# Softplus in a four-layer Mamba tower: the last term added by VectorE instead of TensorE, and the transposes of u issued ahead of the C rows

## The chip, the cores and the metric

One Trainium2 chip, eight NeuronCores (two dies of four). Each core runs the same program on its own four images (64 tokens of 192 features) with all the weights; the cores do not talk to each other. The metric is the device time in microseconds (us) of the slowest core for one execution.

## The reference, cut to what matters

Patches are embedded into 192 features, four Mamba layers follow, then a LayerNorm, a mixture of eight experts with top-2 routing, and another LayerNorm. All is float32. The part of a layer that this case is about:

```python
dbl = jnp.einsum('bti,ei->bte', xc, xpw)
dt, Bs, Cs = jnp.split(dbl, [DT_RANK, DT_RANK + D_STATE], axis=-1)
dt = jax.nn.softplus(jnp.einsum('btr,dr->btd', dt, dtw) + dtb)
dA = jnp.exp(jnp.einsum('btd,dn->btdn', dt, A))
dBu = (dt * xc)[..., None] * Bs[:, :, None, :]
# h = dA_t * h + dBu_t ; y_t = sum over the 16 states of h * C_t
```

## The kernel before

Every tensor of a layer lies as 128 channels on the partitions, three such chunks (C = 3), and 64 tokens in the free dimension, so one whole tensor of the inner width is 128x192. The 16 states are worked in eight units of two states (128x384 each). Each engine has its own instruction queue, written out by hand, and semaphores tie them together; the order within a layer is given by four lists (`PE_ORDER`, `ACT_ORDER`, `DVE_ORDER`, `POOL_ORDER`).

**The softplus.** softplus(v) is computed as max(v, 0) + ln(1 + z) with z = exp(-|v|). TensorE writes v/2 into the PSUM tile `dt_in` (in bank `psX2`, named psX in the trace; L409). ScalarE takes its absolute value (`xabs`, L693), z (`zexp`, L695) and ln(1 + z) (`lnw`, L697). TensorE adds `xabs` and `lnw` onto `dt_in` by matmuls with the identity (L422, L425). VectorE makes `wm1` = (1 + z) - 1 (L853) and `rest` = z - wm1 (L855), which is what the rounding of 1 + z dropped; TensorE adds that too (L427, with the semaphore `sum_mm`). VectorE then writes `dt` = max(z/2, dt_in) (L857).

**What waits for dt.** VectorE multiplies u = dt * xc (L966) and then the first two units of dBu (steps B0, B1, L867); ScalarE exponentiates the decays of unit 0 straight from dt (step D0, six instructions, L706); GpSimd multiplies dt by the decay rates for five other units (steps A, L1101). The scans of the eight units (L879, L884), one after another on VectorE, come next: units 0, 1, 3, 2, 5, 4, 6, 7.

**The B and C rows.** GpSimd splits the B and C projections into bf16 parts (`BCs`, five operations, the last is L1084, semaphore `bc_lo`). TensorE then spreads the rows over the partitions by matmuls: 4 for B (`B_rows`, into psB) and 16 for C (`C_rows`, into psC), both L460. VectorE reads the B rows in steps B0 and B1; ScalarE copies the C rows to SBUF (`Cb`, L722) after D0, the uT copy (L717) and two more decays (L712).

**The other six units of dBu** come from TensorE (`outer_pair`, steps P0, P1, P2, L454), from the transposed u: `u_transposes` (12 matmuls, L437) writes psO, ScalarE copies it to `uT` (L717). Ahead of P0 TensorE also starts the y accumulation (`y_skip`, L477) and adds one block of zeros (L542), work that changes no value. A few such zero matmuls (L537, L542) stand where TensorE would else be idle.

**The end of a layer.** TensorE sums the states (`y_sum`, L489), VectorE gates (L908), TensorE projects (L499), and the norm leads to the next layer.

Of the kernel before, what the change touches and what calls it, by code (L numbers as in the profile page):

```python
# [93 lines left out]
def tower_program(nc, patches, tok_w, tok_b, in_w, xp_w, dt_w, out_w, lngb, gtok, smalls, a_log,  # L94
# [4 lines left out]
    ALU = mybir.AluOpType  # L99
# [3 lines left out]
    with ctx:  # L103
        def sb(name, shape, dt=fp32):
            return ctx.enter_context(nc.sbuf_tensor(name, shape, dt))
# [4 lines left out]
        def sem(name):  # L110
            return ctx.enter_context(nc.semaphore(name))

        ident = sb("ident", [128, 128])
# [46 lines left out]
        zexp = sb("zexp", [128, C, NTOK])  # L161
        lnw = sb("lnw", [128, C, NTOK])
        wm1 = sb("wm1", [128, C, NTOK])
        rest = sb("rest", [128, C, NTOK])
        dt = sb("dt", [128, C, NTOK])
# [61 lines left out]
        dt_in = psX2[:, 0:C * PAD].rearrange("p (c n) -> p c n", c=C)[:, :, 0:NTOK]  # L227
# [46 lines left out]
        wm1_done, rest_done, lnw_done = sem("wm1_done"), sem("rest_done"), sem("lnw_done")  # L274
        sum_mm, dt_done, u_done = sem("sum_mm"), sem("dt_done"), sem("u_done")
# [29 lines left out]
        with nc.Block() as block:  # L305
# [49 lines left out]
            def _(pe):  # L355
# [20 lines left out]
                def in_proj_conv(l):  # L376

                    for c, k in IN_ORDER:
                        pe.wait_ge(xT_done, 2 * l + k + 1)
                        mm = in_half(l, xin_bank[c][:, 0:PAD], c, k)  # L380
                        if k == 1:
                            mm.then_inc(xin_mm, 1)

                def in_proj_gate(l):
                    if l == 0:
                        pe.wait_ge(ld_gate, 16)
                    for c in range(C):
                        for k in range(2):
                            mm = in_half(l, psZ[:, c * PAD:(c + 1) * PAD], C + c, k)
                    mm.then_inc(z_mm, 1)  # L390

                def x_proj(l):

                    for c in range(C - 1):
                        pe.wait_ge(xc_done, C * l + c + 1)
                        pe.matmul(psB[:, 1, 0:PAD], xpw_sb[:, l, c, :], xc[:, c, :], start=(c == 0), stop=False,
                                  skip_group_check=True)
                    pe.wait_ge(xc_done, C * (l + 1))
                    pe.matmul(psB[0:32, 1, 0:PAD], xpw_sb[:, l, C - 1, 0:32], xc[:, C - 1, :], start=False, stop=True,
                              skip_group_check=True).then_inc(low_mm, 1)  # L400
                    b_tokens(l)
                    dt_proj(l)
                    pe.matmul(psB[:, 1, 0:PAD], xpw_sb[:, l, C - 1, :], xc[:, C - 1, :], start=False, stop=True,
                              skip_group_check=True).then_inc(bc_mm, 1)
# [14 lines left out]
                def softplus_sum(l):  # L419

                    pe.wait_ge(xabs_done, l + 1)
                    pe.matmul(dt_in, ident[:, :], xabs[:, :, :], start=False, stop=False, skip_group_check=True)  # L422
                    keep_busy(BUSY["softplus"])
                    pe.wait_ge(lnw_done, l + 1)
                    pe.matmul(dt_in, ident[:, :], lnw[:, :, :], start=False, stop=False, skip_group_check=True)  # L425
                    pe.wait_ge(rest_done, l + 1)
                    pe.matmul(dt_in, ident[:, :], rest[:, :, :], start=False, stop=True,  # L427
                              skip_group_check=True).then_inc(sum_mm, 1)

                def u_transposes(l):  # L430
                    pe.wait_ge(u_done, l + 1)
                    pe.wait_ge(BT_done, 2 * (l + 1))
                    if l < LAYERS - 1:
                        pe.wait_ge(gain_done, l + 1)
                    for c in range(C):
                        for h in range(2):
                            mm = pe.matmul(uT_out[h * NTOK:(h + 1) * NTOK, c, :], u[:, c, :], ident[:, :],  # L437
                                           start=True, stop=True, skip_group_check=True)
                    mm.then_inc(uT_mm, 1)
# [18 lines left out]
                def broadcasts(dst, first, count, done):  # L458
                    for n in range(count):
                        mm = pe.matmul(dst[:, state_cols(n, 1)], selb[:, first + n:first + n + 1].to_broadcast([128, 128]), BCs[:, :],  # L460
                                       start=True, stop=True)
                        if n % NB == NB - 1 or n == count - 1:
                            mm.then_inc(done, 1)

                def B_rows(l):
                    pe.wait_ge(bc_lo, l + 1)
                    if l == 0:
                        pe.wait_ge(sel_done, 1)
                    broadcasts(B_all, 0, NB_DVE, B_mm)

                def C_rows(l):
                    broadcasts(C_all, NST, NST, C_mm)

                def y_skip(l):

                    pe.wait_ge(xd_done, l + 1)
                    pe.matmul(psY[:, 0:CT], ident[:, :], xd[:, :, :].rearrange("p c n -> p (c n)"),  # L477
                              start=True, stop=False, skip_group_check=True)
# [24 lines left out]
                def gain_rows(l):  # L503

                    pe.wait_ge(BT_done, 2 * (l + 1))
                    if l == 0:
                        pe.wait_ge(ld_lngb, 16)
                    for k in range(2):
                        mm = pe.matmul(psO[0:NTOK, k * DK:(k + 1) * DK], lngb_sb[:, l, k, 0:1].to_broadcast([DK, NTOK]),
                                       ident[0:DK, 0:DK], start=True, stop=True)  # L510
                    mm.then_inc(gain_mm, 1)
# [22 lines left out]
                def keep_busy(n, bank=psY):  # L534

                    for i in range(n):
                        pe.matmul(bank[:, :], zeros[:, :], zeros[:, 0:1].to_broadcast([128, 512]), start=True, stop=True)  # L537

                def add_zeros(n):

                    for i in range(n):
                        pe.matmul(psY[:, CT:512], zeros[:, :], zeros[:, 0:1].to_broadcast([128, 512 - CT]), start=False,  # L542
                                  stop=False, skip_group_check=True)
# [5 lines left out]
                for l in range(LAYERS):  # L549
                    pe.wait_ge(ld_in[l], 16)  # L550
                    in_proj_conv(l)
                    in_proj_gate(l)
                    if l == 0:
                        pe.wait_ge(ld_xp, 32)
                    else:
                        pe.wait_ge(ld_lay[l], LDLAY)
                    keep_busy(BUSY["x_proj"])
                    x_proj(l)
                    if l < LAYERS - 1:
                        gain_rows(l)  # L560
                    if l == LAYERS - 1:
                        keep_busy(BUSY["abs"])
                    softplus_sum(l)
                    B_rows(l)
                    C_rows(l)
                    u_transposes(l)
                    y_skip(l)
                    add_zeros(BUSY["uT"])
                    for step, i in PE_ORDER:
                        dict(P=outer_pair, Y=y_sum)[step](l, i)  # L570
                    out_proj(l)
                    if l == LAYERS - 1:
                        residual_transposes()
                    if l < LAYERS - 1:
                        residual_in(l)
                        keep_busy(BUSY["norm"])
                        norm_out(l)
                        keep_busy(BUSY["in_proj"])
# [8 lines left out]
                          stop=True).then_inc(hT_mm, 1)  # L587
# [228 lines left out]
            def _(dve):  # L816
# [33 lines left out]
                def softplus_out(l):  # L850

                    dve.wait_ge(zexp_done, l + 1)
                    dve.tensor_scalar(wm1[:, :, :], zexp[:, :, :], 1.0, 1.0, ALU.add, ALU.subtract).then_inc(wm1_done, 1)  # L853
                    dve.wait_ge(wm1_done, l + 1)
                    dve.tensor_tensor(rest[:, :, :], zexp[:, :, :], wm1[:, :, :], ALU.subtract).then_inc(rest_done, 1)  # L855
                    dve.wait_ge(sum_mm, l + 1)
                    dve.scalar_tensor_tensor(dt[:, :, :], zexp[:, :, :], 0.5, dt_in, ALU.mult,  # L857
                                             ALU.max).then_inc(dt_done, 1)

                def times_B(l, i):  # L860
                    n0, n = U0[i], NU[i]
# [345 lines left out]
```

## Time and profile before

| what | value |
|---|---|
| time, median of 3 runs | 131.34 us (131.09 to 131.76) |
| the profiled execution's own time | 130.95 us |
| its span on the slowest core (core 1) | 129.2 us |
| spans of the eight cores | 128.0 to 129.2 us |
| mean granted TensorE clock of the cores | 0.994 to 1.000 |
| busy share: TensorE, VectorE, ScalarE, GpSimd | 91%, 64%, 51%, 39% |
| one layer (from one dt write to the next, core 1) | 22.7 us |

Spans are from a core's first to its last instruction; the device time is 1.75 us longer than the longest of them. PE is the TensorE matmul, PEld its weight load, DVE VectorE, ACT ScalarE, POOL GpSimd. A float32 matmul shows as two records. A matmul's record includes its way through the array, so records overlap and the pitch of their starts says how fast they stream.

### The profile page before, as it was taken

How to read it: one execution, taken by the hardware profiler on the slowest of the kernel's cores; microseconds unless marked ns; L12 is line 12 of the kernel's file. 1: busy time of each engine (PE TensorE's matmuls, PEld its weight loads, DVE VectorE, ACT ScalarE, POOL GpSimd, SP SyncE). 2: the span in 40 equal slices, each digit the busy share in tenths (PEclk: the TensorE clock that was granted, in tenths of full speed). 3: DMA queues.
4: the chain of work that ended last, by engine and by line, in shares of the span. 5: the costliest groups of instructions: out<-in, count | busy, mean ns of one | idle time of the engine just before them, and what ended most of it. 6: DMA issues, size and time to landing. Idle time of an engine off the chain costs nothing.

```text
span 129.2 us, 2645 instructions; the slowest of 8 cores (128.0 to 129.2 us)
## 1 busy us (share of the span) xinstructions
PE 117.8 (91%) x926; PEld 85.0 (66%) x926; DVE 82.3 (64%) x222; ACT 65.7 (51%) x188; POOL 50.3 (39%) x79
## 2 busy tenths in 40 slices
PE   6999998998999899899989989988999999999970
PEld 2369776875877687587768748766975434647840
DVE  6626479964737996473799747379975578825121
ACT  3004889703686980368698036859801265508101
POOL 4001589920158992014799302479930000000000
PEclk9999999999999999999999999999999999999999
DMA  2994998000059299999999999980000000000000
GB/s 77 218 205 91 274 275 193 11 3 0 0 138 223 47 238 212 251 288 295 289 266 289 272 256 243 262 218 10 3 0 5 0 0 0 0 5 0 0 0 15
DMA packets 8068, 16.70 MB, mean 129 GB/s; under 512 B 1948, under 2 KB 4440, under 8 KB 8056
## 3 DMA queue, kind: packets, MB, share of 16 engines
q1 hardware_dynamic: 7256, 16.22, 49.7%
q10 hardware_dynamic: 800, 0.32, 1.4%
q8 instruction: 7, 0.11, 0.4%
q14 instruction: 5, 0.04, 0.1%
HBM read 16.49 MB, written 0.05 MB: 128 GB/s over the span
## 4 chain that ended last, share of the span: by engine, by line
PE 78%; DVE 8%; ACT 8%; issue 5%
PE psY L489 18%; PE psY L537 7%; PE psY L629 6%; ACT dA L706 5%; PE psZ L373 4%; PE psO L499 4%; PE psC L373 3%; DVE hs L879 3%; PE psX L409 3%; PE psX L454 2%; PE psC L609 2%; PE psB L609 2%; PE psZ L454 2%; PE psO L363 2%; PE psX L425 2%
## 5 line engine op out<-in xcount | busy, mean ns | idle before, releaser
L489 PE MATMUL psY<-hs,ident 128*128 128x192 f32 x128 | 24.1, 339 | 0.1
L489 PEld LDWEIGHTS psY<-hs,ident 128*128 128x128 f32 x128 | 20.4, 189 | 3.1 <-DVE hs L900 1.2
L706 ACT ACTIVATE dA<-dt,na_sb 128x60 f32<-128x60 f32 x72 | 18.2, 335 | 4.3 <-DVE dt L857 4.3
L1110 POOL TENSOR_TENSOR hs<-hs,Cb 128x384 f32<-128x384 f32 x20 | 19.5, 995 | 0.0
L1101 POOL TENSOR_TENSOR dtA<-dt,na_sb 128x384 f32<-128x384 f32 x20 | 16.6, 851 | 1.7 <-POOL BCs L1084 1.7
L537 PE MATMUL psY<-zeros 128*128 128x512 bf16 x41 | 12.9, 454 | 1.0 <-DVE zeros L936 1.0
L712 ACT ACTIVATE dA<-dtA 128x360 f32<-128x360 f32 x20 | 9.1, 497 | 2.3 <-POOL dtA L1101 2.3
L735 ACT ACTIVATE lnv<-mv,veps_col 64x1 f32<-64x1 f32 x4 | 1.2, 295 | 17.2 <-DVE mv L913 17.2
L1119 POOL TENSOR_TENSOR xTb<-xT,lngb_sb 96x128 f32<-96x128 f32 x4 | 1.6, 395 | 18.3 <-DVE xT L934 18.3
L629 PE MATMUL psY<-wo_sb,hs 128*64 128x192 f32 x96 | 8.5, 329 | 0.0
L537 PEld LDWEIGHTS psY<-zeros 128*128 128x128 bf16 x41 | 4.3, 113 | 5.9 <-issue 3.0
L879 DVE TENSOR_TENSOR_SCAN hs<-dA,psX 128x384 f32<-128x384 f32 x8 | 7.6, 950 | 0.5
L629 PEld LDWEIGHTS psY<-wo_sb,hs 128*64 128x64 f32 x96 | 6.6, 137 | 1.3 <-issue 0.5
L454 PE MATMUL psB<-Bd,uT 64*128 64x128 f32 x48 | 7.5, 289 | 0.0
L879 DVE TENSOR_TENSOR_SCAN hs<-dA,psZ 128x384 f32<-128x384 f32 x8 | 7.4, 928 | 0.0
L789 ACT ACTIVATE dA<-hb 128x384 f32<-128x384 f32 x8 | 4.1, 521 | 6.4 <-DVE hb L1000 6.2
L743 ACT ACTIVATE lnv<-mv,eps_col 64x1 f32<-64x1 f32 x2 | 0.6, 294 | 10.8 <-DVE mv L913 10.8
L1127 POOL TENSOR_TENSOR xd<-xc,sm_sb 128x192 f32<-128x192 f32 x4 | 2.0, 511 | 10.3 <-ACT xc L679 10.3
L373 PE MATMUL psZ<-xT,inw_sb 96*128 96x128 f32 x48 | 6.0, 275 | 0.0
L499 PE MATMUL psO<-outw_sb,yg 128*64 128x192 f32 x24 | 4.7, 333 | 1.4 <-DVE yg L908 1.4
L454 PEld LDWEIGHTS psB<-Bd,uT 64*128 64x128 f32 x48 | 5.9, 187 | 0.0
L454 PE MATMUL psX<-Bd,uT 64*128 64x128 f32 x24 | 3.6, 284 | 2.4 <-DVE hs L879 2.4
(181 smaller groups left out, 252.6 us busy)
## 6 DMA issues: line engine op xcount, KB each, us to landing
wo_sb<-in_wo_dram SPq DMA_DIRECT2D x8, 576.0 KB, 15.5
wia_sb<-in_wi_dram SPq DMA_DIRECT2D x8, 288.0 KB, 13.7
inw_sb<-in_in_w_dram SPq DMA_DIRECT2D x3, 576.0 KB, 7.1
bi_sb<-in_bi_dram SPq DMA_DIRECT2D x2, 768.0 KB
wib_sb<-in_wi_dram SPq DMA_DIRECT2D x16, 96.0 KB, 14.1
outw_sb<-in_out_w_dram SPq DMA_DIRECT2D x4, 288.0 KB, 4.2
xpw_sb<-in_xp_w_dram SPq DMA_DIRECT2D x4, 192.0 KB
wia_sb<-in_wi_dram SPq DMA_DIRECT2D x8, 96.0 KB, 13.7
```

The lines of the kernel that those rows point to most:

```text
L373: return pe.matmul(dst, inw_sb[:, l % 2, k, e * 128:(e + 1) * 128], xT[:, l, k, :], start=(k == 0), stop=(k == 1))
L454: mm = pe.matmul(by_state(dBu(i), i)[:, c, :, :], uT[rows, c, :], Bd[rows, 2 * j:2 * j + 2, :], start=True, stop=True, skip_group_check=True)
L489: mm = pe.matmul(y_in, ident[:, :], by_state(unit(hs, i), i)[:, :, n, :], start=False, stop=last, skip_group_check=True)
L499: mm = pe.matmul(psO[0:NTOK, 0:D], yg[:, c, :], outw_sb[:, l, c, :], start=(c == 0), stop=(c == C - 1))
L537: pe.matmul(bank[:, :], zeros[:, :], zeros[:, 0:1].to_broadcast([128, 512]), start=True, stop=True)
L609: mm = pe.matmul(up_bank[p % 2][half][o * NTOK:(o + 1) * NTOK, 0:HALF], hT[:, 0, 0:NTOK], wia_sb[:, 2 * p + o, half * HALF:(half + 1) * HA ...
L629: mm = pe.matmul(down[o * NTOK:(o + 1) * NTOK, :], hgT[:, p % 2, f, o * NTOK:(o + 1) * NTOK], wo_sb[:, 2 * p + o, f, :], start=(p == 0 and ...
L706: a = act.activation(seqs(by_state(unit(dA, i), i)[:, c, n, :])[:, :, 1:T], seqs(dt[:, c, :])[:, :, 1:T], ACT.Exp, scale=na_sb[:, l, c, U0 ...
L712: act.activation(seqs(unit(dA, i))[:, :, 1:T], seqs(unit(dtA, i))[:, :, 1:T], ACT.Exp).then_inc(dA_done, 1)
L879: dve.tensor_tensor_scan(unit(hs, i), unit(dA, i), dBu(i), 0.0, ALU.mult, ALU.add).then_inc(scan_done, 1)
L1101: pool.tensor_tensor(by_state(unit(dtA, i), i), dt[:, :, :].unsqueeze(2).to_broadcast([128, C, n, NTOK]), na_sb[:, l, :, n0:n0 + n].unsque ...
L1110: pool.tensor_tensor(by_state(unit(hs, i), i), by_state(unit(hs, i), i), Cb[:, U0[i]:U0[i] + n, :].unsqueeze(1).to_broadcast([128, C, n, N ...
```

## The change

The matmul of `rest` goes; the matmul of `lnw` now ends the sum and signals it. The operation that writes `dt` adds `rest` to `dt_in` and takes no maximum with z/2. In TensorE's queue `u_transposes` stands ahead of `C_rows`.

```diff
                     pe.wait_ge(lnw_done, l + 1)
-                    pe.matmul(dt_in, ident[:, :], lnw[:, :, :], start=False, stop=False, skip_group_check=True)
-                    pe.wait_ge(rest_done, l + 1)
-                    pe.matmul(dt_in, ident[:, :], rest[:, :, :], start=False, stop=True,
+                    pe.matmul(dt_in, ident[:, :], lnw[:, :, :], start=False, stop=True,
                               skip_group_check=True).then_inc(sum_mm, 1)
...
                     softplus_sum(l)
                     B_rows(l)
+                    u_transposes(l)
                     C_rows(l)
-                    u_transposes(l)
                     y_skip(l)
...
                     dve.tensor_tensor(rest[:, :, :], zexp[:, :, :], wm1[:, :, :], ALU.subtract).then_inc(rest_done, 1)
+                    dve.wait_ge(rest_done, l + 1)
                     dve.wait_ge(sum_mm, l + 1)
-                    dve.scalar_tensor_tensor(dt[:, :, :], zexp[:, :, :], 0.5, dt_in, ALU.mult,
-                                             ALU.max).then_inc(dt_done, 1)
+                    dve.tensor_tensor(dt[:, :, :], rest[:, :, :], dt_in, ALU.add).then_inc(dt_done, 1)
```

## Rows read from the trace of the kernel before

**Rows 1.** Page: its head, and the chain that ended last, by engine.

```profile
span 129.2 us, 2645 instructions; the slowest of 8 cores (128.0 to 129.2 us)
...
PE 78%; DVE 8%; ACT 8%; issue 5%
```

**Rows 2.** Waits of VectorE: total us, times, longest.

```profile
DVE dt L857 <- PE psX L427: 2.9, 4, 0.7
```

**Rows 3.** Chain in order of time, second layer: start us, us, what.

```profile
39.64 0.34 PE psX L427 x2
...
40.39 1.53 ACT dA L706 x6
...
49.42 2.23 PE psY L489 x12
```

**Rows 4.** Timeline, second layer, up to dt: start us, us, engine, what.

```profile
38.93 0.36 DVE L855 TENSOR_TENSOR rest<-zexp,wm 128x192 f32<-128x192 f32 x1
39.05 0.59 PE L425 MATMUL psX<-lnw,ident 128*128 128x192 f32 x2
39.48 0.49 PE L427 MATMUL psX<-rest,ident 128*128 128x192 f32 x2
39.84 0.23 POOL L1084 CAST BCs<-rem 32x64 bf16<-32x64 f32 x1
40.00 0.35 DVE L857 SCALAR_TENSOR_TENSOR dt<-zexp,psX 128x192 f32<-128x192 f32 x1 [0.72 <-PE psX L427]
```

**Rows 5.** The same timeline, from the B rows to the scans.

```profile
40.12 0.29 PE L460 MATMUL psB<-BCs,selb 128*128 128x64 bf16 x4 [0.16 <-POOL BCs L1084]
40.23 0.54 PEld L460 LDWEIGHTS psC<-BCs,selb 128*128 128x128 bf16 x16
40.39 0.36 DVE L966 TENSOR_TENSOR u<-dt,xc 128x192 f32<-128x192 f32 x1
40.49 3.32 POOL L1101 TENSOR_TENSOR dtA<-dt,na_sb 128x384 f32<-128x384 f32 x4 [0.43 <-POOL BCs L1084]
40.78 0.56 DVE L867 TENSOR_TENSOR psX<-u,psB 128x384 f32<-128x384 f32 x1
40.81 0.64 PEld L437 LDWEIGHTS psO<-ident,u 128*64 128x64 f32 x12
40.81 0.88 PE L437 MATMUL psO<-ident,u 128*64 128x128 f32 x12
41.26 0.56 DVE L867 TENSOR_TENSOR psZ<-u,psB 128x384 f32<-128x384 f32 x1
41.62 0.59 PE L477 MATMUL psY<-xd,ident 128*128 128x192 f32 x2
41.82 0.47 ACT L717 ACTIVATE uT<-psO 128x384 f32<-128x384 f32 x1
41.95 0.95 DVE L879 TENSOR_TENSOR_SCAN hs<-dA,psX 128x384 f32<-128x384 f32 x1
42.05 0.30 PE L542 MATMUL psY<-zeros 128*128 128x320 bf16 x1
42.34 0.37 PE L454 MATMUL psO<-Bd,uT 64*128 64x128 f32 x1
42.98 0.63 ACT L722 ACTIVATE Cb<-psC 128x256 f32<-128x256 f32 x2
43.01 0.27 PE L454 MATMUL psB<-Bd,uT 64*128 64x128 f32 x1
43.66 0.93 DVE L879 TENSOR_TENSOR_SCAN hs<-dA,psB 128x384 f32<-128x384 f32 x1
```

**Rows 6.** One line's instructions: a VectorE add of SBUF and PSUM.

```profile
L1065 DVE TENSOR_TENSOR dsum<-psY,hpad x1: 358/358/358, 124.2 to 124.2; 128x192 f32<-128x192 f32 x1
```

**Rows 7.** Windows: stretch, PE, PEld, DVE, ACT, POOL busy, granted clock, DMA.

```profile
28.00:32.00 4.00, 3.27 (x20) 2.04 (x19) 1.52 (x7) 0.85 (x3) 0.00 (x0) 1.00 0.00 0
40.00:44.00 4.00, 3.29 (x49) 2.56 (x51) 3.79 (x7) 3.61 (x13) 3.57 (x6) 1.00 0.50 115
```

**Rows 8.** Timeline: the zero matmuls at the start, and after layer four.

```profile
0.99 5.30 PE L537 MATMUL psY<-zeros 128*128 128x512 bf16 x12 [0.99 <-DVE zeros L936]
...
98.62 2.99 PE L537 MATMUL psY<-zeros 128*128 128x512 bf16 x13
```

## The prediction

> **What bounds the kernel now.** I read the spans of the cores and the page's chain first [rows 1]: the cores are level, no engine is busy all the time, and the end hangs on a chain of hand-overs that is mostly TensorE's. So what counts is the latency of each link and not the sum of an engine's work. The list of waits then shows that VectorE stands idle before each of its four dt writes until the matmul of `rest` has ended, 2.9 us in all [rows 2]. The chain in order of time shows that this is a link of it: `rest` matmul, dt, the six decays of unit 0, then the first scan [rows 3]. The timelines of the four layers have the same steps at the same distances; I work on the second, on core 1.
>
> From the first scan on, VectorE is nearly without a gap up to the last unit: scans start at 41.95 and 43.66 with one more between them [rows 5], and the layer's last twelve y matmuls start at 49.42 [rows 3]. What brings the first scan forward, with its inputs, brings the layer's end forward; what delays a later scan takes that back.
>
> **The matmul of `rest`.** Both records of `lnw` span 39.05 to 39.64; those of `rest` end at 39.97, and dt starts at 40.00 [rows 4]. Without `rest` the sum is whole at 39.64, 0.33 earlier; with the same 0.03 to VectorE, dt would start at 39.67. As a check, two records at the streaming pitch of 0.16 (starts 39.48 and an end at 39.97 for a record of 0.33) are 0.32. The weight loads go with it, but they ran beside the matmuls; I count nothing for them.
>
> **The write of dt.** It needs `rest` in SBUF: that ends at 39.29, 0.38 before 39.67, so the new wait of VectorE finds it done, and nothing stands behind it that could go first. Where that cover were gone, each 0.1 would show as 0.1. The old operation takes 0.355; the nearest row for the new one, an add of a PSUM and an SBUF tile of the same shape, has 0.358 [rows 6]. Both bounds of its price, 0.355 and 0.358, make no difference.
>
> **From dt to the first scan.** Before, u and the first decay start 0.39 after dt starts (40.39). After, 40.06. Two steps need u: B0 and the transposes. Before, B0 starts 0.39 after u, at 40.78; after, at 40.45. It also needs the B rows, whose start hangs on GpSimd's cast: that ends at 40.07, and the four matmuls span 40.12 to 40.41 [rows 4, 5]. The change moves neither, so B0 is at 40.45, 0.01 after the rows' earliest use (40.41 + 0.03). This cover is thin. If the rows were 0.1 late, B0 and B1 would end at 41.60 instead of 41.50 (B1 starts 0.48 after B0 and takes 0.56 [rows 5]); the scan needs the decays anyway, at 40.06 + 1.53 = 41.59 [rows 3], and would lose 0.01. The first scan follows the decays: 41.95 becomes 41.62, a gain of 0.33.
>
> GpSimd starts its multiplies at 40.49, 0.14 after dt is whole; after, at about 40.17, if its cast (end 40.07) lets it go in 0.1; the bounds are 0.14 and 0.42 (the old distance from the cast) behind 40.07, of which the second would leave them where they are. I take 0.14 behind dt, because the old 0.42 ended just so. Its first result is then ready at 41.0 (3.32 for four), and the decay that uses it comes only after the uT copy, at 41.9. Even at the second bound it would be ready at 41.3.
>
> **The transposes ahead of the C rows.** They start 0.06 after u, at 40.48 instead of 40.81, and take 0.88: 41.36. ScalarE's copy follows the decays and starts 0.13 after the transposes' end before; after, it wants 41.49 and finds them done since 41.36. The cover is the same. Had the C rows stayed ahead, their loads (40.23 to 40.77) would have held the transposes at about 40.8, and the uT copy with P0 would have stayed late. So the move is needed for the full gain; alone it would be worth nothing, since u came at 40.75 anyway.
>
> What moves back is the 0.54 of C rows, now behind the transposes. The transposes' loads end at 41.12, 0.17 later the array takes a new shape of weights (the gap before `y_skip` in the trace: 41.45 to 41.62), so the C rows run from 41.29 to 41.83, `y_skip` starts at about 41.85, the zeros 0.43 behind it at 42.28, and P0 0.13 behind them (0.30 record, of which 320 columns at 2.4 GHz stream in 0.13) at about 42.41. Before, P0 starts at 42.34, when the uT copy lets it; the copy is now ready at 41.96, so TensorE's own queue takes over as what P0 waits for, and P0 does not move forward. It ends at 43.28 before [rows 5], at 43.35 after. Its first reader, the third scan, starts at 43.66 before and wants 43.33 after. The loss is about 0.02 to 0.05; the bounds are 0 (P0 as before, with the weight loads pulled ahead) and 0.2 (the 0.17 gap twice). I take 0.02.
>
> The C rows themselves end near 41.95; ScalarE's copy reads them at 42.98 before and 42.65 after, 0.7 of cover. No DMA is moved: the queue of SyncE is untouched, and the next layer's weights wait on the gate projection, not on this stage.
>
> **The sum.** 0.33 - 0.02 = 0.31 per layer, four layers: 1.24 us. The experts behind layer four have nothing changed and start earlier by the same amount. The profiled execution takes 130.95, so 129.7; against the median of the runs, which stands 0.39 above it, 131.34 - 1.24 = 130.1 us, or 0.94% less. A difference under 0.5% (0.66 us) cannot be told from none.
>
> **The clock.** TensorE's idle time before the B rows grows from 0.16 to 0.49. The granted clock is 1.00 in that stretch and also in the one around the norm, where TensorE is as little busy (3.27 of 4 us against 3.29) [rows 7]. I count nothing.
>
> The Trainium skill (TensorE: Matmul & The Clock Gate, Part 1) says that a monitor of TensorE's recent activity halves its clock when it finds too little; by it the removed matmul could cost more than it gives, and this trace, at 1.00 there, shows no such fall. The price is the rival below.
>
> **Rivals.**
>
> (a) P0 late by the upper bound, 0.2 behind 42.34: it ends at 43.48, the third scan starts at 43.51 instead of 43.33, and all behind it is as late: 0.33 - 0.18 = 0.15 per layer, 130.7 us. For it: three loads of different shapes now follow one another. Against it: weights are loaded ahead of the running matmul. Partial losses lie between, 130.3 to 130.7.
>
> (b) Something else releases the scans, and dt's gain waits there: the B rows over 0.4 late, or GpSimd's multiplies, unmoved at 40.49, setting the later scans and the products with C. 131.3 us. Against it: the decays of unit 0 are the last to end before the first scan by 0.1, and ScalarE comes to the first multiplied unit 0.6 after GpSimd has it.
>
> (d) The numbers as worked out but the layers' ends gain more, because a hand-over behind gets lucky: 129.6. Nothing speaks for it.
>
> **How the numbers follow.** Forecast (0.27 to 0.33 per layer, 130.0 to 130.3 us): 0.60. Rival (a) and parts of it: 0.20, a third of it over 130.68, the bound of 0.5%. (b): 0.08. (c): 0.08. (d): 0.04. Range: from 129.6, (d), to 131.0, which takes in all of (a) and the spread of a median of few runs (0.3); what is left out is (b) and (c), 0.16. Faster: 0.60 + 0.13 + 0.04 = 0.77; within 0.5%: 0.07 + 0.08 = 0.15; slower 0.08.
>
> **What the changed profile would show.** dt starts 0.62 behind the start of `lnw`'s matmul instead of 0.95, and VectorE's waits before dt fall from 2.9 to about 1.6 us. The first decay still starts with u, and the first scan with the end of the decays. TensorE's waits before the B rows rise to about 0.5 each. The transposes start before the C rows, P0 about 0.7 after the first scan instead of 0.4 (42.34 against 41.95), and the third scan 1.71 behind the first, as before; 1.9 would be rival (a). The granted clock is 1.00 in each layer; 0.5 anywhere is (c). One layer lasts 22.4 instead of 22.7. The prediction is wrong if any other input of the first scan than the decays ends last by more than 0.1, or if P0 has become the bound.

## The result and the profile after

The changed kernel takes 131.76 us (median of 14 runs, 131.06 to 132.30) against 131.12 us before (14 runs beside them, 130.72 to 131.86): ratio 1.0041, 95% interval 1.0023 to 1.0058. Forecast were 130.1 us in a range of 129.6 to 131.0. So the change made the kernel slower, by about 0.5 us, where 1.24 us less were expected. The medians in this document are of all executions; the ratios leave out those few in which the cores of one die were slower at a lower granted clock, so a ratio need not be the quotient of two medians.

The granted clock of the cores is 0.994 to 1.000, as before; nothing of the difference lies there. The chain that ended last is another one (slowest core, core 5):

```profile
span 129.7 us, 2633 instructions; the slowest of 8 cores (128.7 to 129.7 us)
...
PE 54%; DVE 19%; issue 11%; ACT 7%; DMA 5%; DVEq 0%; SPq 0%
```

Before, TensorE carried 78% of it [rows 1]; now it is 54%, and the scans of VectorE (L877) are 12% where they were 3%. The waits of core 1 (total, times, longest):

```profile
DVE dt L856 <- PE psX L425: 1.8, 4, 0.5
```

VectorE waits 0.46 for the sum in each layer instead of 0.72 [rows 4]; about 0.4 was forecast. The timeline of the second layer on core 1, up to u, lies 0.14 later than in [rows 4] as a whole:

```profile
39.19 0.59 PE L425 MATMUL psX<-lnw,ident 128*128 128x192 f32 x2
...
39.89 0.35 DVE L856 TENSOR_TENSOR dt<-rest,psX 128x192 f32<-128x192 f32 x1 [0.46 <-PE psX L425]
...
39.97 0.23 POOL L1082 CAST BCs<-rem 32x64 bf16<-32x64 f32 x1
...
40.26 0.29 PE L458 MATMUL psB<-BCs,selb 128*128 128x64 bf16 x4 [0.48 <-POOL BCs L1082]
...
40.27 0.36 DVE L964 TENSOR_TENSOR u<-dt,xc 128x192 f32<-128x192 f32 x1
...
40.38 3.32 POOL L1099 TENSOR_TENSOR dtA<-dt,na_sb 128x384 f32<-128x384 f32 x4 [0.17 <-POOL BCs L1082]
```

dt starts 0.70 behind the start of the `lnw` matmul: 0.95 before, 0.62 forecast. The same timeline, on to the third scan, beside [rows 5]:

```profile
40.69 0.88 PE L435 MATMUL psO<-ident,u 128*64 128x128 f32 x12
...
41.50 0.64 PE L458 MATMUL psC<-BCs,selb 128*128 128x64 bf16 x16
...
41.71 0.47 ACT L715 ACTIVATE uT<-psO 128x384 f32<-128x384 f32 x1
...
41.83 0.95 DVE L877 TENSOR_TENSOR_SCAN hs<-dA,psX 128x384 f32<-128x384 f32 x1
...
41.97 0.57 PE L475 MATMUL psY<-xd,ident 128*128 128x192 f32 x2
...
42.38 0.30 PE L540 MATMUL psY<-zeros 128*128 128x320 bf16 x1
...
42.61 0.37 PE L452 MATMUL psO<-Bd,uT 64*128 64x128 f32 x1
...
42.70 0.93 DVE L877 TENSOR_TENSOR_SCAN hs<-dA,psZ 128x384 f32<-128x384 f32 x1
...
43.28 0.27 PE L452 MATMUL psB<-Bd,uT 64*128 64x128 f32 x1
...
43.66 0.95 DVE L877 TENSOR_TENSOR_SCAN hs<-dA,psB 128x384 f32<-128x384 f32 x1
```

Taking off the 0.14, P0 begins at 42.47 instead of 42.34 and ends at 43.41 instead of 43.28. The first scan is 0.26 earlier than before; the third starts 1.83 behind it instead of 1.71. Near the end of the first layer VectorE's timeline (core 1) shows something that no layer of before has. Before:

```profile
25.01 0.93 DVE L879 TENSOR_TENSOR_SCAN hs<-dA,psZ 128x384 f32<-128x384 f32 x1
26.07 0.56 DVE L900 TENSOR_TENSOR hs<-hs,psC 128x384 f32<-128x384 f32 x1
```

After:

```profile
24.72 0.93 DVE L877 TENSOR_TENSOR_SCAN hs<-dA,psZ 128x384 f32<-128x384 f32 x1
26.20 0.56 DVE L898 TENSOR_TENSOR hs<-hs,psC 128x384 f32<-128x384 f32 x1 [0.56 <-DVE hs L877]
26.68 0.55 DVE L882 TENSOR_TENSOR_SCAN hs<-dA,psB 128x192 f32<-128x192 f32 x1
```

The product with C of unit 6 (C6) needs only the scan above it, and starts 1.48 behind that scan's start; in the first layer of before, and in the other layers of both kernels, it starts 1.06 to 1.07 behind. In the third layer the centring, the VectorE step that subtracts the mean ahead of the norm, is late in the same way. Before:

```profile
76.26 0.17 DVE L913 BATCH_NORM_AGGREGATE mv<-bst 64x2 f32<-64x6 f32 x1
76.53 0.41 DVE L928 SCALAR_TENSOR_TENSOR cent<-psO,mv,gain_sb 64x192 f32<-64x192 f32 x1
```

After:

```profile
76.16 0.17 DVE L911 BATCH_NORM_AGGREGATE mv<-bst 64x2 f32<-64x6 f32 x1
76.79 0.41 DVE L926 SCALAR_TENSOR_TENSOR cent<-psO,mv,gain_sb 64x192 f32<-64x192 f32 x1 [0.46 <-DVE mv L911]
```

It started 0.27 behind the statistics, now 0.63. Of these 0.36, only 0.10 is left at the dt of the fourth layer: VectorE's next step, a copy, waited 0.73 for TensorE before and waits 0.47 now.

**Where the time went.** The starts of VectorE's operations are so regular that each layer can be cut in two: from the first y gating operation (yg, L908 before) of the layer ahead to dt (in the first layer, from the first convolution step), and from dt to the layer's own first y gating operation. Medians over the eight cores of the profiled executions, with the distance from the first convolution step to the end of VectorE's last operation, and the device time less the longest core span, median over the runs:

| kernel | to dt, layers 1 to 4 | dt to yg, layers 1 to 4 | conv to end | outside the spans |
|---|---|---|---|---|
| before | 6.61, 11.07, 11.01, 11.01 | 11.67, 11.67, 11.67, 11.67 | 116.20 | 1.81 |
| after | 6.35, 10.82, 10.75, 10.85 | 12.23, 11.82, 11.81, 11.82 | 116.26 | 2.17 |
| order_only | 6.60, 11.07, 11.01, 11.01 | 11.81, 11.82, 11.82, 11.81 | 116.76 | 1.79 |
| softplus_only | 6.35, 10.82, 10.75, 10.85 | 12.20, 11.78, 11.78, 11.78 | 116.12 | 2.16 |
| extra_wait | 6.68, 11.15, 11.08, 11.18 | 12.09, 11.67, 11.67, 11.67 | 117.01 | 2.15 |
| one_wait | 6.28, 10.74, 10.68, 10.68 | 11.82, 11.82, 11.82, 11.82 | 115.47 | 1.78 |
| one_extra | 6.60, 11.07, 11.01, 11.01 | 12.09, 11.67, 11.67, 11.67 | 116.60 | 1.78 |
| two_extra | 6.61, 11.07, 11.01, 11.01 | 12.09, 11.67, 11.67, 11.67 | 116.62 | 1.79 |
| four_extra | 6.60, 11.07, 11.01, 11.01 | 11.68, 11.67, 11.67, 11.67 | 116.20 | 2.04 |
| swapped_waits | 6.28, 10.75, 10.69, 10.79 | 12.23, 11.81, 11.81, 11.81 | 116.00 | 2.17 |
| one_wait_skip_early | 6.28, 10.75, 10.68, 10.68 | 11.67, 11.67, 11.67, 11.67 | 114.88 | 1.79 |
| skip_early_C_first | 6.28, 10.74, 10.68, 10.68 | 11.85, 11.85, 11.85, 11.85 | 115.61 | 1.79 |
| skip_early_no_zeros | 6.28, 10.75, 10.69, 10.69 | 11.67, 11.67, 11.67, 11.67 | 114.89 | 1.77 |

Before against after: dt is 0.26 earlier in each layer (-1.03), dt to yg 0.145 longer in each (+0.58), the two late steps +0.42 and +0.10, and +0.36 outside the spans, the one part that no core's trace holds. The sum is +0.43, inside the interval of the measured difference (0.30 to 0.76).

### The profile page after: what moved, and what is told of

Read it like the earlier page. It is cut to its first block, busy times and chain, and to the rows that moved or that the text cites. A ratio compares the mean times of both kernels' runs of the same rounds, so it can differ in the third digit from the quotient of the medians.

```text
span 129.7 us, 2633 instructions; the slowest of 8 cores (128.7 to 129.7 us)
## 1 busy us (share of the span) xinstructions
PE 116.1 (90%) x918; PEld 83.4 (64%) x918; DVE 82.6 (64%) x222; ACT 65.8 (51%) x188; POOL 50.3 (39%) x79
## 4 chain that ended last, share of the span: by engine, by line
PE 54%; DVE 19%; issue 11%; ACT 7%; DMA 5%; DVEq 0%; SPq 0%
DVE hs L877 12%; PE psY L487 7%; PE psY L627 6%; DMA tokw_sb<-in_tok_w_dram 5%; ACT dA L704 5%; PE psZ L373 4%; PE psO L497 4%; PE psC L373 3%; PE psY L535 3%; PE psX L409 3%; PE psB L607 2%; PE psC L607 2%; DVE hs L898 2%; PE psX L425 2%; PE psB L396 2%
## 5 line engine op out<-in xcount | busy, mean ns | idle before, releaser
L487 PE MATMUL psY<-hs,ident 128*128 128x192 f32 x128 | 23.5, 336 | 1.1 <-DVE hs L898 1.1
L877 DVE TENSOR_TENSOR_SCAN hs<-dA,psX 128x384 f32<-128x384 f32 x8 | 7.6, 951 | 0.6
L877 DVE TENSOR_TENSOR_SCAN hs<-dA,psZ 128x384 f32<-128x384 f32 x8 | 7.4, 928 | 0.0
L373 PEld LDWEIGHTS psZ<-xT,inw_sb 96*128 96x128 f32 x48 | 5.7, 192 | 0.0
```

Of the source, the lines that this page charges most:

```text
L373: return pe.matmul(dst, inw_sb[:, l % 2, k, e * 128:(e + 1) * 128], xT[:, l, k, :], start=(k == 0), stop=(k == 1))
L487: mm = pe.matmul(y_in, ident[:, :], by_state(unit(hs, i), i)[:, :, n, :], start=False, stop=last, skip_group_check=True)
L877: dve.tensor_tensor_scan(unit(hs, i), unit(dA, i), dBu(i), 0.0, ALU.mult, ALU.add).then_inc(scan_done, 1)
```

## The experiments

Each ran in five rounds beside the kernel before; ratios are to that.

**The two halves of the change.** order_only is the kernel before with this alone:

```diff
                     B_rows(l)
+                    u_transposes(l)
                     C_rows(l)
-                    u_transposes(l)
```

> The kernel before with the transposes of u ahead of the C rows, and nothing else. Theory A (the move makes TensorE late for P0): dt stays where it is, P0 starts 2.7 us behind dt instead of 2.34, the third scan 3.77 behind dt instead of 3.66, dt to yg is 11.81 in every layer instead of 11.67, so the time is 0.5 to 0.6 us longer than before (about 1.004). Rival B (the prediction's: the move costs about 0.02 per layer): dt to yg stays at 11.67 to 11.70 and the time is that of before.

131.67 us, ratio 1.0037 (1.0016 to 1.0059), dt to yg 11.81: theory A. Moved behind the transposes, the C rows make P0 and the third scan late, at a price seven times that of the prediction (0.14 per layer for 0.02). The rows of its second layer on core 1 (dt starts at 39.53) are:

```profile
41.14 0.64 PE L460 MATMUL psC<-BCs,selb 128*128 128x64 bf16 x16
...
41.35 0.47 ACT L717 ACTIVATE uT<-psO 128x384 f32<-128x384 f32 x1
...
42.03 0.30 PE L542 MATMUL psY<-zeros 128*128 128x320 bf16 x1
...
42.26 0.37 PE L454 MATMUL psB<-Bd,uT 64*128 64x128 f32 x1
...
43.31 0.95 DVE L879 TENSOR_TENSOR_SCAN hs<-dA,psB 128x384 f32<-128x384 f32 x1
```

The uT copy is done at 41.82; P0 starts 0.44 later, behind the zeros, and the third scan 3.78 behind dt, where [rows 5] had 3.66.

softplus_only is the changed kernel with that move undone.

> The changed kernel with the C rows ahead of the transposes again, so only the softplus part of the change. Theory A: dt comes 0.25 earlier in each layer and nothing takes it back but the stalls of VectorE's instruction fetch that the extra wait instruction brings (0.42 in layer one, 0.1 in layer three): 4 x 0.25 - 0.5, so 0.4 to 0.6 us faster than before (0.996), dt to yg 11.67 to 11.75 outside layer one. Rival B (the prediction's: without the move the transposes stay behind the C rows' loads and the gain in dt is lost): dt to yg is 11.9, no faster than before.

131.41 us, 1.0018 (0.9995 to 1.0041). Neither: dt to yg is 11.78 (12.20 with the late step of layer one). In the second layer on core 1, where dt starts at 39.78:

```profile
40.84 0.88 PE L435 MATMUL psO<-ident,u 128*64 128x128 f32 x12
...
41.76 0.49 ACT L715 ACTIVATE uT<-psO 128x384 f32<-128x384 f32 x1
...
42.15 0.89 ACT L710 ACTIVATE dA<-dtA 128x360 f32<-128x360 f32 x2
...
42.68 0.95 DVE L877 TENSOR_TENSOR_SCAN hs<-dA,psZ 128x384 f32<-128x384 f32 x1
...
43.55 0.93 DVE L877 TENSOR_TENSOR_SCAN hs<-dA,psB 128x384 f32<-128x384 f32 x1
```

The transposes do stay behind the C rows' loads, and ScalarE's uT copy and the decay behind it are late for the second scan (2.90 behind dt instead of 2.82 before), which makes 0.11 by the third; and theory A had not counted the 0.35 outside the spans. With these in, 4 x (-0.26 + 0.11) + 0.52 + 0.35 = +0.27, as measured. Within the change, the move is no help: dt to yg is 11.82 with it, 11.78 without.

**The extra wait.** extra_wait is the kernel before with the changed kernel's second wait:

```diff
+                    dve.wait_ge(rest_done, l + 1)
                     dve.wait_ge(sum_mm, l + 1)
```

> The kernel before with one more wait (on the rest semaphore, long fulfilled) ahead of the wait for the sum in VectorE's queue; the same arithmetic. Theory A (VectorE's instructions are fetched in blocks of 128, one more instruction per layer puts the step C6 of layer one and the centring of layer three first in a block, and each waits for the fetch): C6 of layer one starts 1.48 us behind the start of the scan ahead of it instead of 1.06, the centring of layer three about 0.3 late; besides, the wait for the sum is an instruction of its own and costs 0.06 per layer: in all 0.6 to 0.8 us longer (1.005). Rival B (the 0.42 has another cause, the earlier dt or the missing matmul): C6 stays at 1.06 and the time grows by at most 0.25.

132.41 us, 1.0091 (1.0057 to 1.0124), theory A, and more than the 1.005 that it gave. dt is 0.07 later in each layer, C6 of layer one 0.42, the dt behind the centring of layer three 0.10, and, which was not expected, 0.34 are added outside the spans. These are all the losses of the changed kernel but the one at P0, with the arithmetic of the kernel before.

one_wait lets both terms count on one semaphore:

```diff
-                    dve.tensor_tensor(rest[:, :, :], zexp[:, :, :], wm1[:, :, :], ALU.subtract).then_inc(rest_done, 1)
-                    dve.wait_ge(rest_done, l + 1)
-                    dve.wait_ge(sum_mm, l + 1)
+                    dve.tensor_tensor(rest[:, :, :], zexp[:, :, :], wm1[:, :, :], ALU.subtract).then_inc(sum_mm, 1)
+                    dve.wait_ge(sum_mm, 2 * (l + 1))
```

> The changed kernel with one wait for both terms: the rest operation and the last matmul of the sum count on one semaphore, so VectorE has as many instructions as before. Theory A: dt comes 0.31 earlier per layer (0.06 more than in the changed kernel), no fetch stall at C6 (1.06), dt to yg 11.81 to 11.87 in all four layers: 4 x (0.31 - 0.16) = 0.6 us faster than before (0.995). Rival B: the stall in layer one is not from the number of instructions: dt to yg of layer one stays at 12.24.

130.23 us, 0.9935 (0.9907 to 0.9963), faster than both kernels: theory A. C6 of layer one is at 1.06 again, the time outside the spans at 1.78, and dt gains 0.33, the prediction's figure.

swapped_waits is the changed kernel with its two waits in the other order.

> The changed kernel with the two waits ahead of dt the other way round: first the one for the sum, then the one for rest. Theory A (of two waits the second is an instruction of its own, and with the late one there the operation starts 0.06 later): dt comes 0.06 to 0.07 earlier in each layer than in the changed kernel (6.28 behind the first convolution instead of 6.35), the number of instructions and with it the stalls stay: 0.25 us faster than the changed kernel, about the time of before (1.001 to 1.002). Rival B: the order of the waits makes no difference, 1.004.

131.29 us, 1.0008 (0.9992 to 1.0024), 0.07 per layer from the order alone: theory A. In the trace of the changed kernel the wait for `rest` is no record of its own, and the wait for the sum is one (line, engine and operation, count, duration):

```profile
L855 DVEq EVENT_SEMAPHORE  x4: 21/21/21, 16.8 to 85.1; - x4
```

**How many instructions.** one_extra, two_extra and four_extra are the kernel before with one, two or four waits more, once, ahead of the first layer:

```diff
                 dve.wait_ge(ld_eye, 16)
+                dve.wait_ge(tok_mm, 1)
```

> The kernel before with a single extra wait in VectorE's queue, once, ahead of the first layer (long fulfilled); every layer's instructions are as before. Theory A (blocks of 128 instructions): C6 of layer one becomes the first instruction of a block and starts 1.48 behind the start of the scan ahead of it instead of 1.06; the centring of layer three is not at the edge and stays; dt to yg of layer one 12.09, the others 11.67: 0.42 us longer. If the 0.36 us that the kernels with four more instructions take outside the spans of the cores comes from the number of instructions too, it may be there or not at one more, which tells how far the edge is. Rival B (the stall needs the wait ahead of dt, not one more instruction): no change.

131.43 us, 1.0025 (1.0006 to 1.0045): theory A. The stall is there with one instruction more that stands 17 us ahead of it:

```profile
24.33 0.93 DVE L879 TENSOR_TENSOR_SCAN hs<-dA,psZ 128x384 f32<-128x384 f32 x1
25.81 0.56 DVE L900 TENSOR_TENSOR hs<-hs,psC 128x384 f32<-128x384 f32 x1 [0.55 <-DVE hs L879]
```

> The kernel before with two extra waits once, ahead of the first layer. Theory A (blocks of 128 instructions of VectorE): the first instruction of the block is now the wait ahead of C6 of layer one, so C6 is late again, by 0.4 to 0.5 us, and nothing else; dt to yg of layer one about 12.1; outside the spans of the cores 1.79, or 2.15 if that edge lies between one and two more instructions. Rival B (one extra instruction was special): no stall.

131.50 us, 1.0027 (1.0004 to 1.0051). The trace shows that the two waits became one instruction (VectorE has 305 records, waits included, as with one extra), so this repeats one_extra, with the same stall. That theory A named the time is luck: it had a wait first behind the edge, and with that, as the next run shows, no stall comes.

> The kernel before with four extra waits once, ahead of the first layer: as many instructions of VectorE at the end as in the changed kernel, none of them in a layer. Theory A (what the changed kernel takes outside the cores' spans, 2.17 us instead of 1.81, comes from the total number of VectorE's instructions): the time outside the spans is 2.15. The block now begins with the third last scan of layer one; if the fetch is late there too, that scan is 0.3 to 0.5 late. Centring of layer three is at the edge (three more would do it, four put the wait ahead of it there): about 0.1 late. In all 0.6 to 0.9 us longer, 1.005 to 1.007. Rival B (the 0.36 needs the waits in the layers): outside the spans 1.79.

131.42 us, 1.0014 (0.9986 to 1.0041). Four waits became two instructions (306 records), so this is the step that two_extra should have been, and the stall is gone:

```profile
24.96 0.93 DVE L879 TENSOR_TENSOR_SCAN hs<-dA,psZ 128x384 f32<-128x384 f32 x1
26.03 0.56 DVE L900 TENSOR_TENSOR hs<-hs,psC 128x384 f32<-128x384 f32 x1
```

None of the late steps that theory A expected in layers one and three came, though it had counted four instructions where two were added. Outside the spans it takes 2.04, where one more instruction takes 1.78 and four more 2.15 to 2.17, so that part does follow the number of instructions.

**The versions that the above points to.** one_wait_skip_early is one_wait and besides takes `y_skip` (0.43 of TensorE) out of P0's way and into the idle time ahead of the B rows:

```diff
                     softplus_sum(l)
+                    y_skip(l)
                     B_rows(l)
                     u_transposes(l)
                     C_rows(l)
-                    y_skip(l)
```

> One wait for both terms, and besides y_skip ahead of the B rows, in TensorE's idle time before them. Theory A (P0 is held by the C rows, y_skip and the zeros that now stand between the transposes and it): without y_skip's 0.43 there P0 starts with the end of the uT copy, the third scan follows the second without a gap, dt to yg is 11.67 again in every layer, and the whole gain of 0.33 per layer stays: 1.3 us faster than before, 0.990. Rival B (the loss of 0.14 per layer is not P0's): dt to yg stays at 11.82, 0.994.

129.80 us, 0.9899 (0.9877 to 0.9921): theory A. P0 ends ahead of need, and the third scan (43.15) follows the second without a gap, 3.66 behind dt:

```profile
39.29 0.49 PE L475 MATMUL psY<-xd,ident 128*128 128x192 f32 x2
...
39.49 0.35 DVE L855 TENSOR_TENSOR dt<-rest,psX 128x192 f32<-128x192 f32 x1 [0.39 <-PE psX L425]
...
39.93 0.29 PE L458 MATMUL psB<-BCs,selb 128*128 128x64 bf16 x4 [0.16 <-POOL BCs L1081]
...
42.30 0.93 DVE L876 TENSOR_TENSOR_SCAN hs<-dA,psZ 128x384 f32<-128x384 f32 x1
...
43.15 0.93 DVE L876 TENSOR_TENSOR_SCAN hs<-dA,psB 128x384 f32<-128x384 f32 x1
```

skip_early_C_first is this with the C rows ahead of the transposes.

> As the run before, but with the C rows ahead of the transposes as in the kernel before. Theory A: the transposes start behind the C rows' loads, 1.05 behind dt instead of 0.80, so the uT copy and the decay behind it on ScalarE are 0.15 to 0.25 late, and the second scan with them: dt to yg 11.80 to 11.87, so 0.6 to 0.8 us faster than before (0.994 to 0.995). Rival B (the order does not matter once y_skip is out of the way): dt to yg 11.67, 0.990.

130.46 us, 0.9950 (0.9931 to 0.9970), dt to yg 11.85: theory A. Once dt is 0.33 earlier and P0's way is free, the move is worth 0.18 per layer.

skip_early_no_zeros has `uT=0` in place of `uT=1` besides.

> As one_wait_skip_early, with no zero matmul ahead of P0. Theory A (P0 waits for the uT copy there, not for TensorE's queue): nothing changes, 0.990, unless the granted clock falls, which it does not at this share of work. Rival B (the zeros still hold P0 or keep the clock up): dt to yg under 11.67, or a granted clock below 0.99 and a longer time.

129.98 us, 0.9877 (0.9844 to 0.9911), with the layer distances and clock (0.993 to 1.000) of one_wait_skip_early: theory A. It cannot be told from that one.

## Why the prediction was wrong

- **The removed matmul: right, 0.33.** one_wait and its kin show 6.61 to 6.28. VectorE's add costs what was read from the dsum row (0.353 for 0.358).
- **"The new wait of VectorE finds it done": the step that failed first.** It is found done, and it still costs; the prediction put the wait at nothing. The working asked whether its data are late, and not what the wait is: one more instruction in VectorE's queue. The late wait became the separate one (0.07 per layer, 0.29 in all; swapped_waits, extra_wait), C6 and the centring became late by their place in the instruction stream (0.52; extra_wait, and one_extra for C6), and 0.36 came outside the spans (0.34 in extra_wait, which adds the wait alone). That is 1.17 us of the 1.67 us between forecast (-1.24) and measured parts (+0.43), and none of it was among the rivals.
- **The transposes ahead of the C rows: mis-sized.** That P0 does not move forward and TensorE's own queue holds it was right. It starts 2.72 behind dt, where 2.74 was forecast (42.41 against 39.67) and 2.34 was before. Its end was placed right too, 3.68 behind dt (43.35), measured 3.66. What failed is the distance from there to the reader: the 0.02 that I took is P0's end at 43.35 less the 43.33 that the scan wants, with no distance at all (0.05 has 0.03), and the third scan, which like dt has two waits ahead of it, starts 0.11 behind P0's last record. That the second wait is what makes 0.11 of 0.03 is shown for dt (swapped_waits), for the scan no run tests it. It comes 3.77 behind dt instead of 3.66, another 0.03 is lost by the layer's end, and per layer that makes 0.145 where I took 0.02 from bounds of 0 and 0.2: 0.50 us of the miss in all. The loss lies inside the stated bounds, near the upper one: rival (a), with 0.18, was close to what happened here, and had a chance of 0.20. That P0 has become the bound is also what the prediction's last sentence names as a sign of being wrong.
- **"Alone it would be worth nothing": wrong in sign.** order_only costs 0.14 per layer. **"Needed for the full gain": right only behind another step.** Without it 11.78 against 11.82 in the change; with `y_skip` gone from P0's way, 11.85 against 11.67.
- **The B rows' thin cover** held: B0 starts 0.40 behind u, as before. **GpSimd's multiplies** start at 0.14 behind dt's end, as taken.
- **The clock, rival (c):** no fall in any profiled execution (0.990 to 1.000 on every core), though TensorE's wait before the B rows rose from 0.16 to 0.48 [rows 5]. By the Trainium skill (TensorE: Matmul & The Clock Gate, Part 1) too little activity halves the clock; in these traces a granted clock of 0.5 is recorded only behind TensorE's last matmul.

## What to carry to other kernels

A wait that is always fulfilled can still cost, because it can become an instruction (here 0.07 where it made the late wait the separate one, and more by what it moved): count what each engine's queue holds before and after, put the late semaphore where the operation itself carries it, or let two producers count on one semaphore. When work is moved behind a step, write out the whole queue up to the next consumer, with the real distance between a producer's last record and its reader (0.11 here), and look for idle time further up that could take another item of it; here the single wait turned a loss of 0.4% into a gain of 0.65%, and `y_skip` ahead of the B rows made it 1.0%.

## What the runs showed of the hardware

**Two waits, one instruction more.** Of two waits ahead of an operation the first is carried by the operation and the second is a record of its own on the queue; where that is the late one, the operation starts 0.07 later (dt 0.11 behind the last matmul record in the changed kernel, 0.03 before). Waits in a row pair up: two made one record (two_extra), four made two (four_extra).

**An edge in VectorE's instruction stream.** Counting VectorE's records, waits included, the two late instructions of the changed kernel are numbers 59 and 187 from 0, 128 apart. In one_extra, C6 is again number 59 and late by 0.42. In four_extra number 59 is the wait ahead of C6, and nothing is late; in the kernel before it is the wait behind C6, and the next scan is 0.05 late. So what stands first behind the edge seems to be issued some 0.4 us late, which is hidden where VectorE is then busy with an operation already issued, and shown where the sequencer first had to wait for that operation's end. The trace's packets of kind "instruction" have one of 8 KB near the first of these places (the trace does not say for which engine), which on core 1 starts 0.57 us behind the scan that follows C6 before, 0.68 behind C6's start after, 0.64 behind it in one_extra, and 0.70 ahead of it in four_extra: it moves with the edge. Near number 187 of the changed kernel (76.79) there is none: the nearest of 8 KB start at 49.67 and 82.09. That the place in the stream decides is shown by one_extra and four_extra; that it is the crossing of a block of instructions is argued, and what happens in the 0.4 us no record shows. The packet at the first place starts behind the late instruction, so its own transfer is not what that one waits for. The Trainium skill (Runtime: NRT & Kernel Launch, Instruction fetch mechanics) says that each engine's sequencer streams its instructions in blocks of 256 and that crossing a boundary is mostly hidden. These runs show late instructions 128 apart and 0.42 us where it is not hidden, and for VectorE here the measurement decides.

**Time outside the spans.** Device time less the longest span is 1.77 to 1.81 us with 304 or 305 records on VectorE, 2.04 with 306 and 2.15 to 2.17 with 308, whatever else the kernel does. A further edge behind the last operation (by the same count number 315) might do this. The traces do not decide it: the instructions executed there are not in them, and the one instruction packet that they record there, 8 KB some 1.1 to 1.2 us behind the end of a core's span on nearly all cores, comes at the same distance with 304 and with 308 records. It stays open.
